# One shared rest tile for the row maxima of a four-round cross-attention

**Trace summary.** One profiled execution on the slowest core, in us unless ns is written; L12 is line 12 of the kernel. 1 busy time (PEld: TensorE's weight loads), 2 busy tenths in 40 slices (PEclk: granted clock), 3 DMA queues, 4 the chain that ended last, 5 costly groups with the idle time before them and its releaser, 6 DMA issues.

```text
span 232.3 us, 4364 instructions; the slowest of 8 cores (230.0 to 232.3 us)
## 1 busy us (share of the span) xinstructions
PE 216.8 (93%) x1706; PEld 178.6 (77%) x1706; DVE 132.5 (57%) x327; ACT 121.7 (52%) x264; POOL 34.4 (15%) x50
## 2 busy tenths in 40 slices
PE   7699989999999999999999999999999799999991
PEld 6696778879978869898995786567777699768580
DVE  0349977668679665413328829999920634062534
ACT  3344676637759954624454731166688613037562
POOL 3025910020000500191004007400000000000000
PEclk9979999999999999999999999999999999999998
DMA  5972799930000000203444426970000000000000
GB/s 78 302 203 45 256 339 333 353 124 1 3 0 0 0 3 0 46 22 65 71 69 71 65 51 187 309 235 0 3 3 4 0 4 0 0 3 0 0 0 18
DMA packets 9238, 18.95 MB, mean 82 GB/s; under 512 B 1946, under 2 KB 6402, under 8 KB 8706
## 3 DMA queue, kind: packets, MB, share of 16 engines
q1 hardware_dynamic: 9218, 18.68, 28.7%
HBM read 16.35 MB, written 0.10 MB: 71 GB/s over the span
## 4 chain that ended last, share of the span: by engine, by line
PE 68%; DVE 17%; ACT 5%; DMA 3%; POOL 2%; issue 2%; SPq 0%; DVEq 0%; POOLq 0%; ACTq 0%
PE ps L416 11%; PE ps L508 10%; PE ps L485 7%; PE ps L494 6%; PE ps L749 4%; PE ps L735 4%; DMA early<-in_wq 3%; DVE wide L1237 3%; PE ps L871 2%; PE ps L815 2%; PE ps L702 2%; PE ps L440 2%; PE ps L591 2%; PE ps L568 2%; PE ps L406 2%
## 5 line engine op out<-in xcount | busy, mean ns | idle before, releaser
L508 PE MATMUL ps<-pt,split 128*128 128x384 f32 (+5 forms) x144 | 35.8, 362 | 0.8 <-DVE pt L1258 0.8
L987 ACT ACTIVATE pt<-ps 128x384 fp32r<-128x384 f32 (+5 forms) x48 | 23.6, 502 | 22.2 <-PE ps L494 22.1
L1258 DVE TENSOR_TENSOR pt<-ps,pt 128x384 fp32r<-128x384 f32 (+5 forms) x48 | 27.1, 569 | 11.7 <-ACT pt L987 11.4
L485 PE MATMUL ps<-split,qr 128*128 128x512 f32 (+3 forms) x117 | 31.9, 399 | 0.8 <-DVE negmin L1237 0.6
L1084 ACT ACTIVATE wide<-ps 128x400 f32<-128x400 f32 (+1 forms) x48 | 21.1, 506 | 15.8 <-PE ps L735 15.6
L1237 DVE CUSTOM_DVE_ANT_0 wide<-ps,bias 128x512 f32<-128x512 f32 (+3 forms) x39 | 24.6, 653 | 6.3 <-PE ps L485 6.2
L508 PEld LDWEIGHTS ps<-pt,split 128*128 128x128 f32 (+1 forms) x144 | 23.9, 189 | 4.6 <-DVE pt L1258 2.4
L494 PE MATMUL ps<-ident,wide 128*128 128x128 f32 (+1 forms) x156 | 25.0, 273 | 0.7 <-ACT wide L980 0.7
L1374 DVE TENSOR_REDUCE negmin<-ps 128x1 f32<-128x512 f32 (+5 forms) x42 | 24.8, 646 | 0.9 <-PE ps L702 0.8
L494 PEld LDWEIGHTS ps<-ident,wide 128*128 128x128 f32 (+1 forms) x156 | 19.3, 137 | 5.3 <-issue 1.4
L485 PEld LDWEIGHTS ps<-split,qr 128*128 128x128 f32 (+1 forms) x117 | 19.6, 185 | 4.5 <-issue 1.6
(11 more groups left out here) (220 smaller groups left out, 331.1 us busy)
## 6 DMA issues: line engine op xcount, KB each, us to landing
early<-in_gu SPq DMA_DIRECT2D x4, 688.0 KB, 8.9
early<-in_w SPq DMA_DIRECT2D x2, 1024.0 KB, 14.3
wqkv<-in_qkv SPq DMA_DIRECT2D x2, 768.0 KB, 16.8
split<-bias SPq DMA_DIRECT2D x32, 45.1 KB
early<-in_down SPq DMA_DIRECT2D x2, 640.0 KB, 11.6
early<-in_wq SPq DMA_DIRECT2D x1, 1024.0 KB, 8.0
early<-in_wo SPq DMA_DIRECT2D x1, 1024.0 KB, 12.5
wgate<-in_wgate SPq DMA_DIRECT2D x2, 512.0 KB, 10.9
```

Of the source, the lines that this page charges most:

```text
L485: last = pe.matmul(dst, w[:, col:col + m], v[:, k0:k1], start=i == 0, stop=i == 2)
L508: last = pe.matmul(ps[:, 6, 0:w], lh[0:kr, c, :], rh[0:kr, tt % RING, 0:w], start=c == 0 and i == 0, stop=c == CHUNKS - 1 and i == 2)
L987: act.activation(pthi[0:kr, tt % RING, 0:w], ps[0:kr, 3 + tt % RING, 0:w], ACT.Copy).then_inc(a["pt_hi"], 1)
L1258: dve.tensor_tensor(ptlo[0:kr, tt % RING, 0:w], ps[0:kr, 3 + tt % RING, 0:w], pthi[0:kr, tt % RING, 0:w].bitcast(FP32), ALU.subtract).then ...
```

**Starting point.**

| | us |
|---|---|
| median of 3 runs | 233.05 (232.71 to 234.15) |
| the profiled execution | 234.31 |
| its span, slowest core | 232.3 |
| TensorE busy in the span | 216.8 (93%) |
| VectorE busy | 132.5 (57%) |
| ScalarE busy | 121.7 (52%) |

**Reference program.**

```python
ci = rms_norm(hidden_states, ln_post_cross_w)
cq = heads(ci @ cq_w, NH, CHD)                 # 16 heads, 100 x 8
ck, cv = split(encoder_outputs @ ckv_w)        # 16 heads, 1444 x 8
scores = einsum('bhqd,bhkd->bhqk', cq / sqrt(8), ck)
p = softmax(scores)                            # needs the maximum of each query's row
cctx = einsum('bhqk,bhkd->bhqd', p, cv)
hidden_states = hidden_states + cctx @ cdense_w
```

**Patch.** The left-over rows of all four rounds share one rest tile of 4 x 32 rows, so there are 39 pieces in place of 42, and each piece of the rest tile is a sum of four matmuls in place of three. The rest tile's pieces come directly after round 0's nine. Its operand is made by the pool engine ahead of the operands of rounds 1 to 3, not copied from them. The first of the 48 tiles waits for the subtraction of the rest's maxima as well. Between the tiles, three pieces go with each step of four tiles (one after each of its first three), and the six-bank ring of the tiles begins with tile 33 in place of 27.

```diff
-WIDE1 = 27
+WIDE1 = 33
-ROWS1 = [(0, u) for u in range(FULL1 + 1)] + [(None, FULL1)] + [(r, u) for r in range(1, ROUNDS) for u in range(FULL1)]
+ROWS1 = [(0, u) for u in range(FULL1)] + [(None, FULL1)] + [(r, u) for r in range(1, ROUNDS) for u in range(FULL1)]
-LAST1 = [NP * (FULL1 + 1) - 1] + [NP * (FULL1 + 2 + r * FULL1) - 1 for r in range(1, ROUNDS)]
+FIRST1 = [0] + [FULL1 + 1 + (r - 1) * FULL1 for r in range(1, ROUNDS)]
+LAST1 = [NP * (first + FULL1) - 1 for first in FIRST1]
...
-            return min(PIECES1, AHEAD1 + t + 1 + min(1, max(t, 0) // 4))
+            return min(PIECES1, AHEAD1 + NP * (t // STEP1) + min(NP, t % STEP1 + 1))
...
                 elif r is None and j == 0:
-                    pe.wait_ge(b["q_p"], 1 + 2 * ROUNDS)
+                    pe.wait_ge(b["q_p"], 3 + ROUNDS)
...
+                elif r is not None and r > 0 and u == 0 and j == 0:
+                    pe.wait_ge(b["q_p"], 3 + ROUNDS + r)
                 wait(pe, b["smax"], n - NP + 1)
                 if r is None:
-                    for q in range(1, ROUNDS):
-                        last = pe.matmul(ps[0:HQ * (ROUNDS - 1), j, 0:k1 - k0], qrest[:, q - 1, :], kst[:, q, k0:k1],
-                                         start=q == 1, stop=q == ROUNDS - 1)
+                    for q in range(ROUNDS):
+                        last = pe.matmul(ps[:, j, 0:k1 - k0], qrest[:, q, :], kst[:, q, k0:k1],
+                                         start=q == 0, stop=q == ROUNDS - 1)
...
                 if c == 0:
-                    pe.wait_ge(b["q_z"], 3 if r == 0 else r + 4)
+                    pe.wait_ge(b["q_z"], r + 4)
...
             for n in range(CHUNKS):
                 s1_piece(n)
                 keep_warm(1, 3)
+            neg1(0)
             for n in range(CHUNKS, AHEAD1 - 1):
                 s1_piece(n)
-            neg1(0)
+            neg1_rest()
             s1_piece(AHEAD1 - 1)
...
-                        if i == STEP1 - 2 and p_ == 0:
-                            neg1_rest()
...
-            for n in range(CHUNKS + 1):
+            for n in range(LAST1[0] + 2):
                 s1_max(n)
             neg1_out(0)
+            for n in range(LAST1[0] + 2, CHUNKS + 1):
+                s1_max(n)
+            neg1_rest_out()
             for n in range(CHUNKS + 1, AHEAD1):
                 s1_max(n)
...
-                    if i == STEP1 - 2 and p_ == 0:
-                        neg1_rest_out()
...
             pool.wait_ge(b["q_p"], 3)
+            for r in range(ROUNDS):
+                pool.tensor_scalar(qrest[:, r, HQ * r:HQ * r + REST1], qfin[:, r, FULL1 * P - (QUADS - 1) * S:S],
+                                   hmask4[:, QUADS - 1:QUADS], None, ALU.mult).then_inc(b["q_p"], 1)
             for r in range(1, ROUNDS):
                 pool.tensor_tensor(qz[:, r, :, :], qfin[:, r, :].unsqueeze(1).to_broadcast([P, QUADS, S]),
                                    hmask4[:, :].unsqueeze(2).to_broadcast([P, QUADS, S]), ALU.mult).then_inc(b["q_p"], 1)
-            pool.wait_ge(b["q_p"], 2 + ROUNDS)
-            for r in range(1, ROUNDS):
-                pool.tensor_copy(qrest[:, r - 1, HQ * (r - 1):HQ * (r - 1) + REST1],
-                                 qf[:, r, FULL1 * P:QUADS * S].bitcast(FP32)).then_inc(b["q_p"], 1)
```

More of the change, by code:

```diff
@@ L158, in build_layers @@
         qz = qr[:, 0, :].rearrange("p (r g q) -> p r g q", r=ROUNDS, g=QUADS)
-        qrest = qr[:, 1, 1024:1024 + (ROUNDS - 1) * HQ * (ROUNDS - 1)].rearrange("p (r c) -> p r c", r=ROUNDS - 1)
+        qrest = qr[:, 1, 1024:1024 + ROUNDS * P].rearrange("p (r c) -> p r c", r=ROUNDS)
         qf = qr[:, 0, :].rearrange("p (r c) -> p r c", r=ROUNDS)
@@ L691, in s1_piece @@
                 elif r is None and j == 0:
-                    pe.wait_ge(b["q_p"], 1 + 2 * ROUNDS)
+                    pe.wait_ge(b["q_p"], 3 + ROUNDS)
                     for q in range(1, ROUNDS):
                         pe.wait_ge(load[f"kst{q}"], 16 * 3 * QUADS)
+                elif r is not None and r > 0 and u == 0 and j == 0:
+                    pe.wait_ge(b["q_p"], 3 + ROUNDS + r)
                 wait(pe, b["smax"], n - NP + 1)
                 if r is None:
-                    for q in range(1, ROUNDS):
-                        last = pe.matmul(ps[0:HQ * (ROUNDS - 1), j, 0:k1 - k0], qrest[:, q - 1, :], kst[:, q, k0:k1],
-                                         start=q == 1, stop=q == ROUNDS - 1)
-                else:
-                    c0, c1 = u * P, min((u + 1) * P, QUADS * S)
-                    last = pe.matmul(ps[0:c1 - c0, j, 0:k1 - k0], qf[:, r, c0:c1], kst[:, r, k0:k1], start=True, stop=True)
+                    for q in range(ROUNDS):
+                        last = pe.matmul(ps[:, j, 0:k1 - k0], qrest[:, q, :], kst[:, q, k0:k1],
+                                         start=q == 0, stop=q == ROUNDS - 1)
+                else:
+                    last = pe.matmul(ps[:, j, 0:k1 - k0], qf[:, r, u * P:(u + 1) * P], kst[:, r, k0:k1],
+                                     start=True, stop=True)
                 last.then_inc(b["s_mm"], 1)
@@ L715, in neg1 @@
                     pe.wait_ge(fold_ok, 2)
-                neg1_rows(0 if r == 0 else FULL1 + 2 + (r - 1) * FULL1, FULL1 + 1 if r == 0 else FULL1)
+                neg1_rows(FIRST1[r], FULL1)
             def neg1_rest():
                 pe.wait_ge(b["nmax"], 2)
-                neg1_rows(FULL1 + 1, 1)
+                neg1_rows(FULL1, 1)
             def st1_tile(t):
@@ L1371, in s1_max @@
                 k0, k1 = PIECES[j]
-                rows = HQ * (ROUNDS - 1) if r is None else REST1 if u == FULL1 else P
                 dve.wait_ge(b["s_mm"], n + 1)
-                dve.tensor_reduce(negmin3[0:rows, slot1(n), j:j + 1], ps[0:rows, j, 0:k1 - k0], AX.X, ALU.max)\
+                dve.tensor_reduce(negmin3[:, slot1(n), j:j + 1], ps[:, j, 0:k1 - k0], AX.X, ALU.max)\
                    .then_inc(b["smax"], 1)
@@ L1377, in s1_max @@
                     dve.wait_ge(b["smax"], n + 1)
-                    dve.tensor_reduce(negs[0:rows, FULL1 + 1, MAX_ROW:MAX_ROW + 1], negmin3[0:rows, REST_SLOT, :], AX.X, ALU.max,
+                    dve.tensor_reduce(negs[:, FULL1, MAX_ROW:MAX_ROW + 1], negmin3[:, REST_SLOT, :], AX.X, ALU.max,
                                       negate=True).then_inc(b["nmax"], 1)
                 if n in LAST1:
-                    first, count = n // NP - u, u + 1
+                    first, count = FIRST1[r], FULL1
                     if r == 0:
@@ L1391, in neg1_out @@
                 dve.wait_ge(b["neg_t"], 1 if r == 0 else r + 2)
-                w = QUADS * S if r == 0 else FULL1 * P
+                w = FULL1 * P
                 dve.tensor_tensor(qf[0:HQ, r, 0:w], ps[0:HQ, 7, 0:w], qf[0:HQ, r, 0:w].bitcast(FP32), ALU.add)\
@@ L1398, in neg1_rest_out @@
                 dve.wait_ge(b["neg_t"], 2)
-                rest = ps[0:HQ, 7, 0:HQ * (ROUNDS - 1)].rearrange("p (r c) -> p r c", c=HQ)[:, :, 0:REST1]
-                dve.tensor_tensor(qf[0:HQ, 1:ROUNDS, FULL1 * P:QUADS * S], rest,
-                                  qf[0:HQ, 1:ROUNDS, FULL1 * P:QUADS * S].bitcast(FP32), ALU.add).then_inc(b["q_z"], 1)
+                dve.wait_ge(b["q_p"], 2 + 2 * ROUNDS)
+                rest = ps[0:HQ, 7, 0:P].rearrange("p (r c) -> p r c", c=HQ)[:, :, 0:REST1]
+                dve.tensor_tensor(qf[0:HQ, :, FULL1 * P:QUADS * S], rest,
+                                  qf[0:HQ, :, FULL1 * P:QUADS * S].bitcast(FP32), ALU.add).then_inc(b["q_z"], 1)
             def u1(r):
```

**Effect.** The kernel now needs 0.52% more time.

The changed kernel took 234.68 us (median of 9 runs, 233.87 to 235.02), the kernel before 233.24 us (9 runs beside them): a ratio of 1.0052, with an interval of 1.0035 to 1.0070. It is slower by 0.8 to 1.6 us, where 0.6 us less was forecast. Ratios, and the counts and means taken over cores, leave out disturbed runs (four cores slower together at a lower clock, or a time over 1.5% above the fastest); the medians of the experiments don't.

The account below looks back on a forecast made before the run. In layer 1's score stage TensorE was taken as the engine on the chain, with VectorE's maxima pacing the first steps. 233.05 - 1.6 (first steps) - 0.1 (later steps) + 1.1 (late first tile) gave 232.4 us, range 231.1 to 233.8.

Parts of the forecast that it names:

- The term for the first tile: Score stage of layer 1, ahead of the 48 tiles: first tile 0.6 to 1.4 us later, 1.1 likeliest.
- The term for the first two steps of tiles: First eight tiles, up to the first value block: six pieces instead of nine, three maxima fewer, 1.6 us less.
- The sum: Whole kernel: 233.05 - 1.6 - 0.1 + 1.1 = 232.45, say 232.4 us.
- The term for the later steps: Steps after the first two: 18 pieces in either kernel, at 0.23 us of TensorE each, counted as 0.1 us less.
- The slower case of the forecast: Score stage: first tile 1.5 us late, first two steps give back only 0.7 us, time 233.9 us; no own chance given.

**Why the prediction was wrong.**

The forecast was 232.4 us, 0.6 less than before; measured were 234.68, 1.2 to 1.4 more.

- **The main cause is VectorE standing still for 2.07 us.** In the changed kernel TensorE's transposes of round 0's maxima come behind all three pieces of the shared rest tile, twelve matmuls that take 3.4 us with the dummy matmuls between them. The maxima are complete at 144.86 us, the transposes start at 147.23, and VectorE, which paces this part, waits for them in program order. In the kernel before that wait was 0.44 us. With the transposes alone moved up, behind the first rest piece, the stage (from the first score piece to the output product) shortened by 1.15 us on every core, from 42.4 to 41.3 us against 41.7 before; cores of low clock (a mean granted clock of 0.987 or less) went from 19 of 72 to 2 of 80, and the ratio to the kernel before from 1.0052 to 1.0012, with an interval (0.9981 to 1.0044) that leaves open on which side of it the time lies. The three maxima that the change removes (0.6 us each, 1.8 together) were spent on 1.6 us of added idle.

- **The term for the first tile failed: 0.6 to 1.4 us later, 1.1 as the likeliest.** It was 2.1 us later. The prediction named VectorE's idle time, but gave it no length: the twelve matmuls were counted as TensorE's work, and not set beside the moment when the maxima were ready. The chain of the profile before had the numbers, six rest matmuls in 1.62 us, hence over 3 us for twelve.

- **The term for the first two steps of tiles held: 1.6 us given back.** They gave 1.8 us (5.25 us became 3.4), with three maxima fewer in them. With the old pace of the pieces put back (one after each tile, not three for four tiles) they took 4.9 us, and the stage was 0.3 us longer.

- **The sum took the first tile's start as a term of its own.** With that tile made free of the rest's subtraction, it started 0.6 us sooner and the output product only 0.1 us, while VectorE still idled for 2.06 us. The start of a consumer that is waiting for VectorE anyway is no term of the sum; VectorE's idle is.

- **The term for the later steps failed by its sign: 0.1 us less.** They took 0.4 us more (27.1 us became 27.5). TensorE's work there is the same, 18 pieces, but at the starts of rounds 1 and 2 it waits for a subtraction that VectorE does behind the third maximum of a step. The fourth piece of a step used to fill that time. With the subtraction put behind the second maximum, the stage fell from 42.4 to 41.8 us.

- **The slower case of the forecast was too mild, and fell outside the range.** It took the first tile as 1.5 us late and 0.7 us given back, 233.9 us, while the range ended at 233.8. With the measured terms the forecast's own sum gives 233.05 + 2.1 - 1.8 + 0.4 = 233.75 us; of the 0.9 us that are left to the measured 234.68, 0.2 is that the kernel before took 233.24 in the runs beside it, and the next point bears on the rest.

- **A falling clock in the slowest core was not in the forecast.** The schedule explains 0.7 us on each core. Behind the idle lies a hole of 1.0 us in TensorE's work and two of 0.2 us; after it TensorE's granted clock fell to 0.50 on core 6 of the profiled execution, which lost 1.1 us, and the metric takes the slowest of eight. 19 of 72 cores have the mean clock that goes with such a fall after the change, 1 of 40 with the holes filled with dummy matmuls. The Trainium skill, page "TensorE: Matmul & The Clock Gate", Part 1, says that a gate sets the array's clock to half by how busy TensorE has been lately, and its section "A second HAM failure mode: psum-queue depth-cycling" tells of a kernel that lost its clock through brief idle times between groups of matmuls. The trace agrees, with 0.84 us busy out of 2 ahead of the fall and 0.50 granted behind it. How much of the 1.2 us the falls cost can only be estimated, from the cores' spans. A core of low clock was the slowest in seven of the nine runs. The slowest core took 232.5 us on average, and 231.7 with those of low clock left out; in 29 runs of the kernel before the two are 231.6 and 231.4. So the difference shrinks from 0.85 to 0.3 us, and the falls would be about 0.5 us. With the subtractions alone moved, the stage was 0.1 us longer than before and the time 1.1 us (16 of 64 cores low); there the slowest core took 232.3 us, 231.4 without the cores of low clock, and 231.3 before: about 0.9 us. With both the transposes and the subtractions moved, stage and time agreed, -1.0 and -1.0 us (none of 40 low). But the kernel with filled holes gained no time that its wide interval could show, so a gain from mending the clock alone stays open.

- **The idea of the change was sound.** With the transposes and the subtractions both moved, the kernel with the shared rest tile took 232.17 us, 0.9957 of the kernel before (0.9939 to 0.9974), with a stage of 40.7 us.

**What to carry to other kernels.**

When work is moved ahead of a small step that another engine waits for, find the moment at which that step's input is ready, and set it beside the new place in program order: the difference is idle time of the waiting engine, whatever the total of work. What moving the step back gains is less if other waits take its place: here 2.1 us of idle went, 0.8 us came, and the stage gained 1.15. Price a stage by the idle of the engine that paces it, not by when its first consumer starts. After taking filler work out of a step, look at each wait that the filler covered.

**What the runs showed of the hardware.**

In the profiled execution of the changed kernel, TensorE's work has holes of 1.0, 0.2 and 0.2 us ahead of the first tile on every core; behind them the granted clock went to 0.50 on core 6 and stayed at 1.00 on the others. Over nine runs a quarter of the cores (19 of 72) have the mean clock of such a fall, and 1 of 40 when dummy matmuls filled the holes. On eight cores such a chance event reaches the metric often: each of the nine runs had at least one core of low clock, and in seven it was the slowest.
